# Layer two with the expert assignment beside the attention's projections, the expert tiles ahead of the attention units, and another order of work inside a unit

**Trace summary.** How to read it: one execution, slowest core, us unless ns; L and a number is a source line. 1 busy time by engine, 2 the same in 40 slices (tenths; PEclk the granted TensorE clock), 3 DMA queues, 4 the chain that set the end, 5 groups by cost and what they waited for, 6 DMA issues and landing times. The chain is left out here.

```text
span 1058.7 us, 20687 instructions
## 1 busy us (share of the span) xinstructions
PE 761.9 (72%) x6848; PEld 577.2 (55%) x6849; DVE 572.9 (54%) x1346; ACT 419.6 (40%) x1162; POOL 289.1 (27%) x303
## 2 busy tenths in 40 slices
PE   1203668956997998996999766618999999834970
PEld 1202434735786776775778655513566665533960
DVE  4596634444554454553557766553567666671431
ACT  1001331344554454553645644413455555420430
POOL 0004607772111011110116777600000000024544
PEclk9999768978999999998999988758699999855995
DMA  1941422775667667467655533116000000001212
GB/s 52 368 177 41 134 67 86 192 218 154 190 185 218 196 206 224 146 194 221 198 138 145 150 99 124 48 49 225 1 1 0 0 0 0 1 13 47 62 44 75
DMA packets 87603, 124.14 MB, mean 117 GB/s; under 512 B 17752, under 2 KB 61408, under 8 KB 85984
## 3 DMA queue, kind: packets, MB, share of 16 engines
q1 hardware_dynamic: 68544, 95.29, 29.6%
q0 software_dynamic: 7168, 14.69, 4.6%
q10 hardware_dynamic: 11808, 13.11, 4.2%
HBM read 72.45 MB, written 50.59 MB: 116 GB/s over the span
## 5 line engine op out<-in xcount | busy, mean ns | idle before, releaser
L964 ACT ACTIVATE attn_sm<-attn_sm,attn_neg 128x128 f32<-128x128 f32 x256 | 99.5, 392 | 49.3 <-DVE attn_neg L1038 45.5
L1007 POOL TENSOR_TENSOR attn_sm<-attn_sm,attn_rc 128x512 f32<-128x512 f32 x34 | 35.3, 1040 | 281.3 <-DVE attn_rc L1042 281.3
L347 POOL DMA_INDIRECT xs<-ln_xn,l_row x96 | 94.2, 981 | 55.2 <-issue 28.8
L995 POOL DMA_INDIRECT ln_xn<-ys,l_row x96 | 93.9, 978 | 29.1 <-issue 23.0
L1353 ACT ACTIVATE mla_prob<-mla_ps_st 128x768 f32<-128x768 f32 x64 | 51.9, 812 | 36.8 <-PE mla_ps_st L1270 36.8
L867 PE MATMUL attn_ps_a<-attn_we,attn_xT 128*128 128x128 f32 x320 | 47.1, 293 | 22.8 <-DMA attn_we<-in_picked 21.6
L1036 DVE TENSOR_TENSOR attn_sm<-attn_ps_s,l_masks 128x512 f32<-128x512 f32 x64 | 43.8, 684 | 36.3 <-PE attn_ps_s L893 36.3
L867 PEld LDWEIGHTS attn_ps_a<-attn_we,attn_xT 128*128 128x128 f32 x320 | 41.6, 201 | 30.6 <-issue 24.6
L1023 DVE SCALAR_TENSOR_TENSOR attn_hid<-attn_th,attn_ps_a 128x256 f32<-128x256 f32 x40 | 16.8, 421 | 75.8 <-ACT attn_th L954 68.6
L1393 DVE TENSOR_REDUCE mla_neg<-mla_ps_s 128x2 f32<-128x256 f32 x64 | 27.2, 424 | 51.5 <-PE mla_ps_s L1249 51.5
L1175 POOL COPY mla_values<-mla_val 128x288 f32 (+1 forms) x8 | 3.6, 452 | 187.2 <-PE mla_ps_o L1283 161.4
(11 more groups left out here) (323 smaller groups left out, 1920.4 us busy)
## 6 DMA issues: line engine op xcount, KB each, us to landing
attn_we<-in_picked SPq DMA_DIRECT2D x160, 128.0 KB, 2.7
vrows<-attn_vb SPq DMA_DIRECT2D x64, 192.0 KB, 4.3
attn_v2s<-vrows SPq DMA_DIRECT2D x16, 768.0 KB
xs<-route_zeros SPq DMA_DIRECT2D x10, 1024.0 KB, 15.8
ys<-attn_yg SPq DMA_DIRECT2D x40, 256.0 KB, 3.2
attn_xg<-xs ACTq DMA_DIRECT2D x38, 256.0 KB, 3.3
all_pack<-in_pack SPq DMA_DIRECT2D x1, 4120.0 KB
attn_v2l<-vloc SPq DMA_DIRECT2D x32, 128.0 KB
```

Source lines behind the costliest of these rows:

```text
L347: pool.indirect_dma_start(out=xs, out_offset=bass.IndirectOffsetOnAxis(ap=row[:, q:q + 1], axis=0), in_=xn[:, q // PICKS, :], in_offset=No ...
L964: last = nc.scalar.activation(sm[n % 4][:, j, :], sm[n % 4][:, j, :], ACT.Exp, bias=neg[n % 4][:, j:j + 1], accum_out=tot[n % 4][:, j:j + 1])
L995: pool.indirect_dma_start(out=back[:, q % NT, :], out_offset=None, in_=ys, in_offset=bass.IndirectOffsetOnAxis(ap=row[:, n * K + k:n * K + ...
```

**Old kernel.**

| what | value |
|---|---|
| time, median of 3 runs | 1062.14 us (1061.94 to 1064.51) |
| the profiled execution's own time | 1060.54 us |
| its span | 1058.7 us |
| layer two: layer norm starts | 696.8 us |
| layer two: attention block's first matmul, first replication of a unit | 713.4 us, 739.4 us |
| layer two: assignment starts, expert stage's first matmul | 925.6 us, 968.3 us |
| last expert tile leaves PSUM, first gather is issued | 1025.0 us, 1028.4 us |
| TensorE busy over the span | 761.9 us (72%) |

**Reference program.**

```python
# layer two, attention (16 heads of 8, causal, 256 tokens, 8 batches)
c_kv = x @ W_dkv.T
q_lat = einsum(q = x @ W_dq.T @ W_uq.T, k_eff)      # k_eff = (W_dq.T @ W_uq.T @ W_uk)
attn = softmax(where(causal, q_lat @ c_kv.T / sqrt(hs), -inf))
y = (attn @ c_kv) @ v_eff                            # v_eff from W_uv.T @ W_o.T
# layer two, experts (8 experts, D = 128, F = 512, one expert per token)
```

```python
E, D, F = (8, 128, 512)
def _layernorm(x, g, b, eps=1e-05):
    mu = jnp.mean(x, axis=-1, keepdims=True)
    var = jnp.var(x, axis=-1, keepdims=True)
    return (x - mu) * jax.lax.rsqrt(var + eps) * g + b
```

**Modification.** Layer two's stages come in another order, and work moves between them.

- `layer_norm` of layer two now also loads the assignment's constants, and SyncE writes the zeros to the rows `xs` there (6 DMAs).
- `dispatch_and_project` is the former assignment with the attention's weight products and projections in the same block. On VectorE the projections' work stands behind all of the assignment's; on ScalarE the seven weight copies stand ahead of the sigmoid; on TensorE the weight products stand ahead of the rank matmuls. The 4 MB of expert weights are loaded in this block, in four pieces.
- `sorted_experts` follows. It ends once its rows are stored; the gather is gone from it.
- `latent_attention` comes last and holds the 64 units alone. GpSimd gathers the expert rows and scales them while the units run, adds the residual for each batch as it is finished, and SyncE stores that batch.
- Inside a unit TensorE's order becomes: scores of the next unit, the maximum's addition, the replication or the turn back or the weighted sum, the transposed mask, the transposed scores. ScalarE's order in a unit is as it was: copy of the query, exponential, and in even units `take` (the copies of the next group's replicated query and key, which release its scores).

```diff
 def layer_norm(...):
+            if zeroed:
+                sp.wait_ge(zeros_set, 1)
+            for rows in zeroed:
+                sp.dma_start(rows, zeros[:].rearrange("p n d -> p (n d)")[:, 0:CH]).then_inc(loaded_ahead, 16)
...
-def dispatch(nc, xn, xnT, res, ident, consts, cT, comb, alpha, slot, eid, combT, xs):
+def dispatch_and_project(nc, xn, xnT, res, ident, identb, consts, cT, comb, alpha, slot, eid, combT, xs, packf, raw, m, loads_ahead):
...
         @block.tensor
         def _(pe):
+            for n in range(NT):
+                last = nc.tensor.matmul(ps_aff[:, n, :], xnT[:, n * P:(n + 1) * P], cT[:], start=True, stop=True)
+            last.then_inc(aff_ready, 1)
             for n, (kind, a, b, dst, rows) in enumerate(weight_steps()):
...
             pe.wait_ge(act_step, 7)
 
+            pe.wait_ge(hot_ready, 1)
+            rank = ps_rank.rearrange("p e n -> p (e n)")
+            nc.tensor.matmul(rank, consts["below"][:], ownb[:].rearrange("p e n -> p (e n)"), start=True, stop=False)
...
             for c in range(4):
                 x = xnT[:, c * CH:(c + 1) * CH]
                 if c >= 2:
                     pe.wait_ge(q_split, c - 1)
...
+            pe.wait_ge(comb_ready, 1)
+            for c in range(4):
+                if c >= 2:
+                    pe.wait_ge(combT_ready, c - 1)
+                for n in range(4):
+                    last = nc.tensor.transpose(ps_T[:, c % 2, n * P:(n + 1) * P], comb[:, 4 * c + n, :], ident[:])
+                last.then_inc(T_ready, 1)
 
         @block.scalar
         def _(act):
-            act.wait_ge(started, 1)
+            act.wait_ge(centred, 1)
+            nc.scalar.square(sq[:], xn[:]).then_inc(summed, 1)
             for n, (_, _, _, dst, rows) in enumerate(weight_steps()):
                 act.wait_ge(pe_step, n + 1)
                 nc.scalar.copy(dst[:], ps_t[0:rows, 0:dst.shape[1]]).then_inc(act_step, 1)
+            act.wait_ge(best_ready, 1)
+            nc.scalar.activation(alpha[:], best[:], ACT.Sigmoid).then_inc(alpha_ready, 1)
+            act.wait_ge(var_ready, 1)
+            nc.scalar.activation(std[:], var[:], ACT.Sqrt).then_inc(std_ready, 1)
             for c in range(4):
                 act.wait_ge(lat_done, c + 1)
...
         @block.vector                       # behind the whole assignment
             link(nc.vector.tensor_copy(eid[:], owner[:]))
+            nc.vector.memset(val[:, :, :, HS:HS + 1], 1.0)
+            nc.vector.tensor_copy(identr[:], ident[:])
+            nc.vector.tensor_copy(pack[:], packf[:])
...
+            for c in range(4):
+                dve.wait_ge(q_hi, c + 1)
+                cols = slice(c * CH, (c + 1) * CH)
+                low(ql[:, cols], qh[:, cols], ps_s[:, c % 2, :]).then_inc(q_split, 1)
...
 def sorted_experts(...):
-            for g in range(4):
-                sp.wait_ge(added, (g + 1) * 4)
-                sp.dma_start(out_v[:, g * 4:(g + 1) * 4], res[:, g * 4:(g + 1) * 4]).then_inc(stored, 16)
-            sp.wait_ge(stored, 64)
+            for k in range(2):
+                sp.wait_ge(y_stored[k], GROUPS // 2 * 16)
...
-            for k in range(2):
-                pool.wait_ge(y_stored[k], GROUPS // 2 * 16)
-            for n in range(NT):
-                pool.indirect_dma_start(out=back[:, n, :], out_offset=None, in_=ys,
-                                        in_offset=bass.IndirectOffsetOnAxis(ap=slot[:, n:n + 1], axis=0)).then_inc(fetched[n // 4], 16)
...
-            for n in range(NT):
-                if n % 4 == 0:
-                    dve.wait_ge(fetched[n // 4], 64)
-                nc.vector.scalar_tensor_tensor(res[:, n, :], back[:, n, :], alpha[:, n:n + 1], res[:, n, :], ALU.mult, ALU.add).then_inc(added, 1)
...
+def latent_attention(nc, res, ident, identb, causal3, causal3T, ones_row, m, back, alpha, slot, ys, out_v):
...
+            with sp.Fori(0, B) as b:
+                after(sp, summed, b + 1)
+                sp.dma_start(out_v[:, bass.ds(b * 2, 2), :], back[:, bass.ds(b * 2, 2), :]).then_inc(stored, 16)
...
+            def finish(b):
+                need("added", (b + 1) * G)
+                tiles = back[:, bass.ds(b * 2, 2), :]
+                done(nc.gpsimd.tensor_tensor(tiles, tiles, res[:, bass.ds(b * 2, 2), :], ALU.add), "summed")
+
+            place(0)
+            for k in range(2):
+                for n in range(k * NT // 2, (k + 1) * NT // 2):
+                    pool.indirect_dma_start(out=back[:, n, :], out_offset=None, in_=ys,
+                                            in_offset=bass.IndirectOffsetOnAxis(ap=slot[:, n:n + 1], axis=0)).then_inc(fetched[k], 16)
+            for k in range(2):
+                pool.wait_ge(fetched[k], 16 * NT // 2)
+                tiles = slice(k * NT // 2, (k + 1) * NT // 2)
+                nc.gpsimd.tensor_tensor(back[:, tiles], back[:, tiles], spread(alpha[:, tiles], D), ALU.mult).then_inc(scaled, 1)
+            pool.wait_ge(scaled, 2)
+            with pool.Fori(1, B) as b:
+                place(b)
+                finish(b - 1)
+            finish(B - 1)
...
             def unit(b, u, first=False, last_batch=False):
-                mask_T(b, u)
-                add_max(b, u)
                 if u + 1 < U:
                     scores(b, u + 1)
                 elif not last_batch:
                     scores(b + 1, 0)
-                scores_T(b, u)
-                if u % 2 == 0 and u // 2 + 1 < G:
-                    rep(b, u // 2 + 1)
-                elif u % 2 == 0 and not last_batch:
-                    rep(b + 1, 0)
-                if u % 2:
-                    if u >= 3:
-                        weigh(b, (u - 3) // 2)
-                    elif not first:
-                        weigh(b - 1, G - 1)
-                else:
+                add_max(b, u)
+                if u % 2 == 0:
+                    if u // 2 + 1 < G:
+                        rep(b, u // 2 + 1)
+                    elif not last_batch:
+                        rep(b + 1, 0)
                     if u >= 4:
                         turn_back(b, u // 2 - 2)
                     elif not first:
                         turn_back(b - 1, G - 2 + u // 2)
+                elif u >= 3:
+                    weigh(b, (u - 3) // 2)
+                elif not first:
+                    weigh(b - 1, G - 1)
+                mask_T(b, u)
+                scores_T(b, u)
...
             dispatch_and_project(...)
             sorted_experts(nc, res, ident, pack, b2, combT, eid, xs, ys)
             latent_attention(nc, res, ident, identb, ..., m, back, alpha, slot, ys, out_v)
```

More of the change, by code:

```diff
@@ L89, in turn, with layer_norm @@
     return nc.tensor.transpose(out, a, ident)
-def layer_norm(nc, stage, x, xn, xnT, ident, first_loads=(), loads_ahead=()):
+def layer_norm(nc, stage, x, xn, xnT, ident, first_loads=(), loads_ahead=(), zeros=None, zeroed=()):
     with ExitStack() as ctx:
@@ L1140, in latent_attention @@
[L1140 to L1152, removed]
+        chain_sem = s.sem("dve_chain")
+        aff_ready, best_ready, alpha_ready, hot_ready, counted, comb_ready, T_ready, combT_ready = (
+            s.sem(n) for n in ("aff_ready", "best_ready", "alpha_ready", "hot_ready", "counted", "comb_ready", "T_ready", "combT_ready"))
@@ L1161, in _ @@
[L1161 to L1179, removed]
+            sp.wait_ge(loaded_ahead, 16 * len(loads_ahead))
@@ L1236, in diagonal @@
[L1236 to L1269, removed]
-                    last = nc.tensor.matmul(o[:, T:T + P], kp[g % 2][r, P:T], q2[u % 2][r, P:T], start=False, stop=True, skip_group_check=True)
-                done(last, "st_done")
@@ L1273, in weigh @@
-            def weigh(b, g):
-                need("exp_done", b * U + 2 * g + 2)
-                need("sum_copied", b * G + g)
-                heads = [(ps_o[ROW * a:ROW * a + ROW], GH * g + a, prob[(2 * g + a // 2) % 4][:, a % 2, :]) for a in range(GH)]
-                if g == 0:
-                    need("v_placed", b + 1)
-                for o, h, p in heads:
-                    nc.tensor.matmul(o[:, 0:T], values[:, 0, h, :], p[:, 0:T], start=True, stop=False, skip_group_check=True)
-                for o, h, p in heads:
-                    last = nc.tensor.matmul(o[:, P:T], values[:, 1, h, :], p[:, T:T + P], start=False, stop=True, skip_group_check=True)
-                done(last, "pv_done")
@@ L1286, in turn_back @@
-            def turn_back(b, g):
-                need("sum_copied", b * G + g + 1)
-                need("normed", b * G + g)
-                for t in range(2):
-                    last = nc.tensor.transpose(ps_t[:, t * P:(t + 1) * P], sumT[:, t * P:(t + 1) * P], ident[:])
-                done(last, "back_done")
-            def unit(b, u, first=False, last_batch=False):
-                mask_T(b, u)
-                add_max(b, u)
-                if u + 1 < U:
-                    scores(b, u + 1)
-                elif not last_batch:
-                    scores(b + 1, 0)
```

(262 more changed lines are left out.)

263 lines of the change are left out of this document (58 added, 205 removed).

**Outcome.** New time over old: 1.101, so slower.

The changed kernel takes 1169.62 us (median of 4 runs, 1167.92 to 1172.37) against 1062.04 us: a ratio of 1.101, 95% interval 1.098 to 1.104. It was forecast at 1052 us; it is 107.6 us slower.

A forecast was written before the change was run, and what follows sets the result against it. Layer two was taken as a row of stages, shortened by what leaves one unless a chain inside another grows: 1062 - 17 - 21 + 1 - 3 + 30 = 1052 us, range 1032 to 1068 us.

The forecast's parts named there:

- side case of 20 us: Attention units: idle gaps let TensorE's granted clock fall, adding 20 us or more, 1072 us; slower was given 0.21.
- wait for the copied key: Attention units: TensorE idles through exponential and copies, 6.25 us a pair against about 5.3; 32 pairs lose 30 us.
- Assignment and projections in one stage: Layer two's assignment (43 us) and projections (26 us) partly overlap beside each other: 52 us for both, 17 us gained.
- The delay of the sigmoid: Joint assignment and projections: ScalarE's weight copies delay the sigmoid, so slots and scatter come about 5 us later.
- the 33 us behind the expert tiles: Gathers, adds and stores move to GpSimd during the units; some 12 us stay, 21 us gained.
- The layer norm with more loads: Layer two's layer norm: zeros and more loads lengthen it by 1 us.
- start at full clock behind busy expert tiles: Start of the attention units: they follow busy expert tiles instead of starting at low clock, 3 us gained.

**Why the prediction was wrong.**

**The main cause.** The new order inside a unit costs 149 us: the changed kernel with only that order put back takes 1020.6 us instead of 1169.6. Of this some 106 us go with TensorE's low clock. In one run with eight more matmuls in each wait, and nothing else changed, the granted clock in the units was 1.00 from 863 us on instead of 0.50, and the time was 1064.0 us. The other 43 us are what the order costs when the clock is high. The forecast summed the units at full clock and left the low clock to a side case of 20 us: that is the step that failed. Why the clock stays low in the new order is open.

**How the order does it.** At half clock, the new order needs 10.55 us for a pair of units. With ScalarE's copies put ahead of its exponential, so that TensorE's wait for the copied key is gone, it needs 8.79 us, and TensorE is busy 60.00 of 60 us. The old order does the same matmuls at the same clock in 7.00 us (844.31 to 851.31 us in the changed kernel with the old unit order). Part of that difference is visible in its rows:

```profile
848.86 0.47 PE L1577 MATMUL mla_ps_s<-mla_kp,mla_qp 32*128 32x128 f32 x2
848.94 0.58 PE L1598 MATMUL mla_ps_st<-mla_q,mla_kp 32*128 32x256 f32 x2
849.13 0.52 PE L1579 MATMUL mla_ps_s<-mla_kp,mla_qp 32*128 32x256 f32 x2
849.31 0.31 PE L1600 MATMUL mla_ps_st<-mla_q,mla_kp 32*128 32x128 f32 x2
849.58 0.58 PE L1561 MATMUL mla_ps_q<-all_m_kh,all_m_pack 128*128 x1
```

Here the scores of the next unit (L1577, L1579) and the transposed scores of this one (L1598, L1600) run side by side: both are through in 0.72 us (848.86 to 849.58). In the changed kernel the transposed scores run first and the next scores behind a mask:

```profile
1003.26 0.58 PE L1598 MATMUL mla_ps_st<-mla_q,mla_kp 32*128 32x256 f32 x2
...
1003.64 0.30 PE L1600 MATMUL mla_ps_st<-mla_q,mla_kp 32*128 32x128 f32 x2
...
1003.88 0.60 PE L1575 MATMUL mla_ps_s<-all_causal,all_identb 128*128 128x256 bf16 x2
...
1004.41 0.47 PE L1577 MATMUL mla_ps_s<-mla_kp,mla_qp 32*128 32x128 f32 x2
...
1004.68 0.52 PE L1579 MATMUL mla_ps_s<-mla_kp,mla_qp 32*128 32x256 f32 x2
...
1005.14 0.69 PE L1585 MATMUL mla_ps_q<-all_m_identr,mla_mpad 128*128 128x128 f32 x2
```

That is 0.73 us for the scores (1004.41 to 1005.14), and 0.62 us for the transposed ones (1003.26 to 1003.88): 1.35 us, 0.6 us more a unit. They read 32 rows each, and those of neighbouring units lie on different rows of the array. The Trainium skill, page "TensorE: Matmul & The Clock Gate", section "Part 3: Packing small matmuls — row/col tiling", says that matmuls on different row groups run concurrently in the array; the two sets of rows above agree. The new order puts full-height matmuls between them. The rest of the 1.8 us a pair lies behind each transposed mask. In the old order the maximum's addition follows it after 0.26 us (847.55 to 847.81 us); in the new one the transposed scores follow it after 0.54 us (1002.72 to 1003.26 us), 0.3 us later.

**The clock.** With the old order the clock rose to 1.00 after some 40 us of units and stayed. With the new one it never rose in 340 us, and with the copies first it never rose either, though the profile shows no wait of TensorE from 850 to 1100 us. The same page of the Trainium skill, section "Why this matters for your kernels", advises to keep TensorE busy without a break so as to leave the lower clock. As far as the profile's busy time can show it, this case doesn't bear that out as a sufficient rule: the granted clock was 0.50 at 60.00 of 60 us busy, 1.00 at 54.35 of 60 us with the added matmuls and 1.00 at 56.36 of 60 us in the old order. That busy time runs on through short gaps: with the copies first, the weight loads ahead of the transposed scores stand idle for 0.41 us.

What differs between the orders is that the same matmuls are spread over more time. At half clock a pair took 7.00 us in the old order, and the clock rose; 8.0 us in the old order with a wait of 1.1 us (937.99 to 945.96 us), and the clock swung, with means of 0.59 to 0.84 in stretches of 20 us; 8.79 us in the new order without its wait and 10.55 us with it, and the clock never rose. These go together, but that the spreading holds the clock down is not shown. The run with the added matmuls speaks against it as the whole reason: there TensorE did 58 matmuls in the 10 us from 850 us, at 0.50, and the clock rose behind them; with the copies first it did as many (344 in 60 us) and the clock stayed. No run varied the kind of the added matmuls, or the lost overlap and the short gaps each by itself.

**Point by point.**

- Assignment and projections in one stage were forecast at 52 us instead of 69. They took 45.3: 23 us gained, not 17. The delay of the sigmoid, and with it of the slots, was sized at 5 us and measured 1.9 (the slots were ready 19.3 us into the stage, before 17.4).
- Of the 33 us behind the expert tiles some 12 were to stay. 3.8 us before the units and 8.3 us behind them stayed, 12.1 us. Right.
- The layer norm with more loads was put at 1 us longer; it was 1 us shorter.
- The units were to start at full clock behind busy expert tiles, worth 3 us. Wrong: the last expert matmul ends 4 us before the first replication, and the clock was 0.50 for the first 20 us of units even with the order inside a unit put back. The unit stage of that run took 190.3 us, 4.4 more than before.
- Together the stage order was forecast at 40 us gained and measured at 42. That the sum came so close is luck in part: the stage of assignment and projections gave 6 us more than forecast, and the start of the units 7 us less.
- That the new order makes TensorE wait for the copied key was read rightly from the order of the calls: TensorE stood idle for 1.70 us once a pair. Its price at full clock was put at 30 us (6.25 us a pair against 5.3). With the added matmuls, at full clock, a pair took 6.72 us against 5.43 in the old order: 41 us in 32 pairs, 43 us in the time. The half with the replication took 4.14 us instead of 3.9, the other 2.6 instead of 2.35, and the 5.3 us were a little low, as pairs at full clock took 5.43 us in the kernel before as well.
- The step that failed is the clock. The forecast summed the units at full clock, named a falling clock as the way to the other side, and priced that at "20 us or more", 1072 us. It cost 106 us. Part of the price could have been read from the kernel before, which ran its first units at 0.50 (744 to 752 us). There a pair took 6.9 us instead of 5.4:

```profile
745.47 0.58 PE L1231 MATMUL mla_ps_q<-mla_kh,mla_pack 128*128 128x256 f32 x1
...
752.38 0.58 PE L1231 MATMUL mla_ps_q<-mla_kh,mla_pack 128*128 128x256 f32 x1
```

  For 32 pairs that is an estimate of 32 x 1.5 = 48 us, more than 20 and less than half of 106. The rest was missed with the overlap: the transposed scores had run side by side with the scores beside them, so moving them away makes the same matmuls take longer, 8.79 us a pair at half clock instead of 7.00 even without the wait.

**What to carry to other kernels.**

When TensorE's instructions are reordered, price the result at both clock levels, and ask at the lower one whether the kernel would get out of it: here an order that costs 1.3 us a pair at full clock came with 106 us of low clock. Look for matmuls of few rows that run side by side in the timeline before separating them. Try a change of order and a change of stages each by itself: together these two were 108 us slower, while the stage order alone is 42 us faster.

**What the runs showed of the hardware that was not expected.**

- With ScalarE's copies ahead of its exponential, TensorE stayed at 1.2 GHz through all the units, though from 850 to 1100 us the profile shows no wait of it and 60.00 of 60 us busy (940 to 1000 us).
- Eight more matmuls a pair, useless ones, made the kernel 105.6 us faster in one run: with them the clock rose to 2.4 GHz.
- A clock that doesn't settle: with the old order and a wait of about 1.1 us a pair, the units alternated between the two levels, 0.59 to 0.84 on the mean of 20 us.
